# Cross-attention: the mixing with the folded value/output weights done for two batches at once, behind the key-context products

**Profiler page.** How to read it: one execution, slowest core, us unless ns; L and a number is a source line. 1 busy time by engine, 2 the same in 40 slices (tenths; PEclk the granted TensorE clock), 3 DMA queues, 4 the chain that set the end, 5 groups by cost and what they waited for, 6 DMA issues and landing times. The chain is left out here.

```text
span 1054.9 us, 23542 instructions
## 1 busy us (share of the span) xinstructions
PE 1006.7 (95%) x8276; PEld 749.4 (71%) x8276; DVE 742.5 (70%) x1407; ACT 567.1 (54%) x1175; POOL 451.4 (43%) x428
## 2 busy tenths in 40 slices
PE   6999999999978699999999999998999999999996
PEld 6888988888856466666666666665677777777774
DVE  4565466457558589999999999989565775685643
ACT  5433443343356477777777777775344344344333
POOL 3422342243254344555555545545345445454222
PEclk9999999999998899999999999999899999999999
DMA  8312211120113722122222222210000000000001
GB/s 246 73 42 41 60 29 50 40 60 20 22 40 88 232 51 50 50 55 59 65 50 50 50 50 50 50 30 0 2 1 16 5 20 20 0 20 20 1 21 40
DMA packets 47682, 49.24 MB, mean 47 GB/s; under 512 B 21792, under 2 KB 31776, under 8 KB 47648
## 3 DMA queue, kind: packets, MB, share of 16 engines
q1 hardware_dynamic: 47648, 48.78, 17.6%
HBM read 31.99 MB, written 4.19 MB: 34 GB/s over the span
## 5 line engine op out<-in xcount | busy, mean ns | idle before, releaser
L803 POOL TENSOR_TENSOR e<-e,q_inv 128x512 f32<-128x512 f32 x128 | 130.8, 1043 | 131.7 <-DVE q_inv L994 131.5
L1392 POOL TENSOR_TENSOR h_lo<-h,h_hi 128x256 f16<-128x256 f32 x112 | 77.3, 692 | 183.2 <-ACT h_hi L1438 182.2
L1181 PEld LDWEIGHTS ps_b<-ident,e 128*128 128x128 f32 x1024 | 116.8, 143 | 47.1 <-issue 21.6
L254 POOL TENSOR_TENSOR prob<-prob,neg_max 128x512 f32<-128x512 f32 x64 | 65.4, 1043 | 194.2 <-DVE neg_max L429 194.2
L1181 PE MATMUL ps_b<-ident,e 128*128 128x128 f32 x1024 | 137.1, 278 | 11.1 <-ACT ekT L877 10.3
L1434 ACT ACTIVATE gate<-ps_c 128x256 f32<-128x256 f32 x112 | 42.9, 383 | 173.7 <-PE ps_c L1614 173.6
L1539 DVE TENSOR_TENSOR h<-ps_c,gate 128x256 f32<-128x256 f32 x112 | 45.3, 405 | 102.8 <-ACT gate L1434 102.8
L1614 PE MATMUL ps_c<-x2T_hi,wg 128*128 128x256 f16 x448 | 105.2, 275 | 3.7 <-DVEq L1474 3.6
L1614 PE MATMUL ps_c<-x2T_lo,wg 128*128 128x256 f16 x448 | 105.1, 275 | 0.0
L1614 PE MATMUL ps_c<-x2T_lo,wu 128*128 128x256 f16 x448 | 104.6, 274 | 0.0
L1614 PE MATMUL ps_c<-x2T_hi,wu 128*128 128x256 f16 x448 | 104.6, 274 | 0.0
(11 more groups left out here) (198 smaller groups left out, 2477.5 us busy)
## 6 DMA issues: line engine op xcount, KB each, us to landing
c_raw<-in_ctx SPq DMA_DIRECT2D x32, 256.0 KB, 3.8
x_raw<-y SPq DMA_DIRECT2D x64, 128.0 KB, 2.3
xb<-in_x SPq DMA_DIRECT2D x8, 512.0 KB, 3.5
k_diag<-kT SPq DMA_DIRECT2D x64, 64.0 KB, 2.4
ctxT<-in_ctxT SPq DMA_DIRECT2D x32, 128.0 KB, 2.3
out<-result SPq DMA_DIRECT2D x8, 512.0 KB, 2.8
xT<-in_xT SPq DMA_DIRECT2D x7, 512.0 KB, 3.4
wg<-in_wgT SPq DMA_DIRECT2D x1, 1792.0 KB, 8.2
```

Source lines behind the costliest of these rows:

```text
L254: pool.tensor_tensor(scores, scores, neg_max[:, s, :].unsqueeze(2).broadcast_to([P, HC, L]), ALU.add).then_inc(shift_done, 1)
L803: pool.tensor_tensor(es, es, q_inv[:, n, b, :].unsqueeze(2).broadcast_to([P, XH, HW]), ALU.mult)\
L1181: ins = pe.transpose(t_bank(b)[:, P * r:P * r + P], e[:, slot, b, P * r:P * r + P], ident[:, :])
L1392: pool.tensor_tensor(h_lo[:, f, :], h[:, f % 2, :], h_hi[:, f, :], ALU.subtract).then_inc(h_ready, 1)
```

**Starting point.**

| | before |
|---|---|
| time, median of 3 | 1056.19 us (1056.12 to 1058.42) |
| profiled execution, time | 1056.72 us |
| profiled execution, span | 1054.9 us |
| granted TensorE clock, mean | 0.986 |
| busy, whole span | TensorE 95%, VectorE 70%, ScalarE 54%, GpSimd 43% |
| busy, 480 to 680 us (8 iterations of the cross-attention) | TensorE 199.43 us, VectorE 187.11 us, ScalarE 157.35 us, GpSimd 105.77 us of 200 us |

**Task.**

```python
qh = jax.nn.softmax(qh, axis=-2) * SCALE      # over the 64 dimensions of a head
kh = jax.nn.softmax(kh, axis=-1)              # over the 512 positions
context = jnp.einsum('bhdn,bhen->bhde', kh, vh)
out = jnp.einsum('bhde,bhdn->bhen', context, qh)
out = jnp.einsum('bcn,oc->bon', out.reshape(b, HIDDEN, -1), Wo) + bo[None, :, None]
```

**Change tried.**

`wvo` becomes block diagonal over the two batches: 128 rows by 128 columns for each head, the second batch's copy in the lower right block, zeros elsewhere (GpSimd writes the zeros at the program's start). One product per head then mixes both batches, with all 128 rows of the sums as weights. The products of `mix` follow `keys_ctx` of the same iteration directly; before, they stood in the next one, between two key projections. The last quarter of the key-context sums goes to the bank Y instead of G, and ScalarE copies the sums in two parts, three quarters and one.

```diff
-        self.wvo = sb("wvo", [P, XH, HW])
+        self.wvo = sb("wvo", [P, XH, 2 * HW])
...
+                pool.memset(cross.wvo[:, :, :], 0.0).then_inc(cross.wvo_zero, 1)
...
                     for odd in range(2):
-                        act.activation(cross.wvo[:, :, :].rearrange("p (j two) c -> p j two c", two=2)[:, :, odd, :],
-                                       S(odd)[:, 0:DC * HW].rearrange("p (j c) -> p j c", c=HW),
-                                       ACT.Copy, scale=HW ** -0.5).then_inc(cross.wvo_ready, 1)
+                        for b in range(2):
+                            rows = slice(HW * b, HW * b + HW)
+                            own = cross.wvo[rows, :, HW * b:HW * b + HW].rearrange("p (j two) c -> p j two c", two=2)[:, :, odd, :]
+                            act.activation(own, S(odd)[rows, 0:DC * HW].rearrange("p (j c) -> p j c", c=HW), ACT.Copy,
+                                           scale=HW ** -0.5).then_inc(cross.wvo_ready, 1)
...
-        m_bank = (G, Y)
+        G_late = Y[:, 0:P]
+        m_bank = G.rearrange("p (j b c) -> p j b c", b=2, c=HW)
...
                 def copy_g(i):
-                    act.wait_ge(g_done, i + 1)
-                    act.activation(gT[:, :], G, ACT.Copy).then_inc(gT_ready, 1)
+                    act.wait_ge(g_done, 2 * i + 1)
+                    act.activation(gT[:, 0:P * (DC - 1)], G[:, 0:P * (DC - 1)], ACT.Copy).then_inc(gT_ready, 1)
+                    act.wait_ge(g_done, 2 * i + 2)
+                    act.activation(gT[:, P * (DC - 1):], G_late, ACT.Copy).then_inc(gT_ready, 1)
...
                         copy_q(i - 1, 1, (1,))
-                        copy_g(i - 1)
                     exp_k(i, 0)
...
                         split_x(i + 1)
+                    copy_g(i)
                     copy_q(i, 0)
...
                 def keys_ctx(i):
 
                     pe.wait_ge(ctxT_in, 32 * i + 32)
-                    for first_j, end_j in ((0, DC - 1), (DC - 1, DC)):
+                    pe.wait_ge(y_ready, i + 1)
+                    pe.sem_inc(waited, 1)
+                    for first_j, end_j, bank in ((0, DC - 1, G[:, 0:P * (DC - 1)]), (DC - 1, DC, G_late)):
...
                 def mix(i):
-                    pe.wait_ge(gT_ready, i + 1)
-                    pe.wait_ge(y_ready, i + 1)
-                    pe.sem_inc(waited, 1)
-                    for b in range(2):
-                        rows = slice(HW * b, HW * b + HW)
-                        for h in range(XH):
-                            half = h % 2
-                            ins = pe.matmul(m_bank[b][HW * half:HW * half + HW, HW * (h // 2):HW * (h // 2) + HW],
-                                            gT[rows, HW * h:HW * h + HW], wvo[rows, h, :], start=True, stop=True)
-                        ins.then_inc(m_done, 1)
+
+                    for h in range(XH):
+                        if h == 0:
+                            pe.wait_ge(gT_ready, 2 * i + 1)
+                        if h == XH - 2:
+                            pe.wait_ge(gT_ready, 2 * i + 2)
+                        half = h % 2
+                        ins = pe.matmul(m_bank[HW * half:HW * half + HW, h // 2, :, :], gT[:, HW * h:HW * h + HW],
+                                        wvo[:, h, :].rearrange("p (b c) -> p b c", b=2), start=True, stop=True)
+                    ins.then_inc(m_done, 1)
...
                         transpose_q(i - 1, 2)
-                        mix(i - 1)
                     project_k(i, 2)
...
                     keys_ctx(i)
+                    mix(i)
                     transpose_q(i, 0)
```

More of the change, by code:

```diff
@@ L45, in __init__ @@
         self.c_raw, self.c_split = sb("c_raw", [P, 2, D]), sb("c_split", [P, 2, D], F32R)
-        self.wvo = sb("wvo", [P, XH, HW])
+        self.wvo = sb("wvo", [P, XH, 2 * HW])
+        self.wvo_zero = sem("wvo_zero")
         self.wvo_done, self.wvo_ready = sem("wvo_done"), sem("wvo_ready")
@@ L373, in copy_wvo @@
                     act.wait_ge(cross.wvo_done, 1)
+                    act.wait_ge(cross.wvo_zero, 1)
                     for odd in range(2):
-                        act.activation(cross.wvo[:, :, :].rearrange("p (j two) c -> p j two c", two=2)[:, :, odd, :],
-                                       S(odd)[:, 0:DC * HW].rearrange("p (j c) -> p j c", c=HW),
-                                       ACT.Copy, scale=HW ** -0.5).then_inc(cross.wvo_ready, 1)
+                        for b in range(2):
[3 more added lines that the diff above has]
+                                           scale=HW ** -0.5).then_inc(cross.wvo_ready, 1)
                 attention(0, True, False)
@@ L767, in load_next @@
                     load_x(i + 1)
-                    sp.wait_ge(g_done, i + 1)
+                    sp.wait_ge(g_done, 2 * i + 2)
                     sp.sem_inc(sp_waited, 1)
@@ L944, in _ @@
                 copy_q(PAIRS - 1, 1, (1,))
-                copy_g(PAIRS - 1)
                 act.wait_ge(p_done, 16 * PAIRS)
@@ L1005, in fold_sums @@
                 def fold_sums(i):
-                    dve.wait_ge(m_done, 2 * i + 2)
+                    dve.wait_ge(m_done, i + 1)
                     dve.wait_ge(kinv_done, i + 1)
                     for b in range(2):
-                        dve.tensor_tensor(m[:, b, :, :], m_bank[b][:, 0:DC * HW].rearrange("p (j c) -> p j c", c=HW),
+                        dve.tensor_tensor(m[:, b, :, :], m_bank[:, :, b, :],
                                           k_inv[:, b, :].unsqueeze(2).broadcast_to([P, DC, HW]), ALU.mult)\
@@ L1199, in keys_ctx @@
                             for b in range(2):
-                                ins = pe.matmul(G[HW * b:HW * b + HW, P * first_j:P * end_j]
-                                                .rearrange("p (j k) -> p j k", k=P),
+                                ins = pe.matmul(bank[HW * b:HW * b + HW, :].rearrange("p (j k) -> p j k", k=P),
                                                 ctxT[:, n, b, :], kT[:, first_j:end_j, b, n, :],
                                                 start=(n == 0), stop=(n == DC - 1))
-                    ins.then_inc(g_done, 1)
+                        ins.then_inc(g_done, 1)
                 def mix(i):
-                    pe.wait_ge(gT_ready, i + 1)
-                    pe.wait_ge(y_ready, i + 1)
-                    pe.sem_inc(waited, 1)
-                    for b in range(2):
-                        rows = slice(HW * b, HW * b + HW)
-                        for h in range(XH):
-                            half = h % 2
-                            ins = pe.matmul(m_bank[b][HW * half:HW * half + HW, HW * (h // 2):HW * (h // 2) + HW],
-                                            gT[rows, HW * h:HW * h + HW], wvo[rows, h, :], start=True, stop=True)
-                        ins.then_inc(m_done, 1)
+                    for h in range(XH):
[7 more added lines that the diff above has]
+                    ins.then_inc(m_done, 1)
                 def output(i):
@@ L1277, in _ @@
                 transpose_q(PAIRS - 1, 2)
-                mix(PAIRS - 1)
                 transpose_q(PAIRS - 1, 3)
```

**Predicted.** TensorE was taken as nearly always busy, except one stretch per iteration paced by VectorE and GpSimd. Added 0.87 us less some 0.08, 15 to 16 times, gave +12 us, copies perhaps 0.5 more; predicted 1068 us, between 1061 and 1072.

**After the run.** The edit cost 0.84% of the run time.

| | before | after |
|---|---|---|
| time, median of 8 | 1057.99 us (1056.12 to 1058.92) | 1067.2 us (1061.46 to 1069.6) |
| ratio | | 1.0084, 95% interval 1.0067 to 1.0101 |
| profiled execution, time | 1056.72 us | 1069.23 us |
| profiled execution, span | 1054.9 us | 1067.4 us |
| granted TensorE clock, mean | 0.986 | 0.978 |

The change makes the kernel slower by 0.67 to 1.01%. The period is the distance from one iteration's first key-context product to the next one's. From the first of them to the last the profiles took 380.84 us before and 387.07 us after: +6.2 us. The other +6.3 us of the span lie outside, 5.2 of them ahead of the loop.

A forecast was written before the change was run, and what follows sets the result against it.

The forecast's parts named there:

- the main term: Mixing added between key-context products and next key projection: +0.87 us less some 0.08, 15 to 16 times, +12 us.
- The old place is free: Between key projections, VectorE's and GpSimd's chains hide the mixing; without it TensorE comes 1.1 us earlier and waits 1.1 longer.
- the 0.08 us that the forecast took off for the old place: Saving per iteration expected from removing the old mixing between the key projections: some 0.08 us.
- What is added: Behind the key-context products: 16 instructions of 64 weight and 128 moving columns, about 0.87 us.
- no wait for the sums: Behind the key-context products: ScalarE copies the first 384 columns while the last part runs, so TensorE does not wait.
- The added time delays VectorE's chain in full: Ahead of the next key projection: the added 0.87 us delays the start of VectorE's chain, which has 0.31 us idle ahead.
- the wide weights: At the stage's start: four smaller copies of the mixed weights instead of two cost perhaps 0.5 us more.
- The loop's sum: Over the cross-attention iterations: +0.87 us less some 0.08 us, 15 to 16 times, +12 us.

**Why the prediction came out as it did.**

The forecast was 1068 us, slower, for the reason that the mixing left a place where it cost nothing and went to one where it delays the loop. Measured: 1067.2 us. The direction and the two places were judged rightly; the size of the main term was not, because one step of the mechanism was wrong, and part of the agreement in the total is luck: some 2 us of the 9.2 come from elsewhere.

**Main cause.** The change is slower because the mixing now stands on TensorE between the key-context products and the next pair's first key projection. With the mixing put back between the second and third key projections, in its new form, the kernel took 1058.91 us (1.0011 of before, 0.9992 to 1.0029), and the loop's period went from 25.00 to 24.77 us, against 24.68 before. Behind the key-context products the mixing adds 0.88 us to TensorE's path; VectorE was 0.56 us late there, so 0.32 us of it lengthen each iteration. No run had the old 32 narrow instructions in the new place, so what the place alone would cost in the old form is not measured.

**The old place is free: right.** It was argued that VectorE's and GpSimd's chains set when the fourth query transposes can start, so that taking the mixing away only lengthens a wait. After the change that wait was 0.98 us instead of 0.21, 0.77 us longer where 1.1 was forecast. With the 16 products of every iteration simply left out, the period was 24.67 us and with them 24.68, so the 0.08 us that the forecast took off for the old place were 0.01.

**What is added: right in size.** The forecast was 0.87 us in the new place, worked out from the key-context products' last part, and no wait for the sums. The trace shows 0.88 us more on TensorE there (4.48 instead of 3.60 us), and both copies of the sums done ahead of their use. (The 0.87 fits the spacing of those weight loads; 16/14 of the 0.80 us that 14 of them took would be 0.91.)

**The added time delays VectorE's chain in full: wrong.** The forecast took +0.79 us for each iteration; the period grew by 0.32 us. The failed step was the reading of VectorE's 0.31 us of idle time ahead of the key maxima as time in which it waits for the projection. The row named TensorE as releaser, but the idle time is 0.31 us in four kernels in which the projection had begun 1.10 to 1.53 us before, and it is gone in the last iteration, ahead of which VectorE's loop does not jump back. In the two kernels in which VectorE really waits, the maxima come 0.74 us after the projection's start. VectorE was still at the previous queries' sums when the projection was there. It works without a pause from 563.34 us, 0.4 of an iteration earlier, so the stretch that goes by its pace was longer than the one forecast.

How much of the 0.88 us this hides is set by the instruction for which VectorE is least late. For the maxima that is 0.70 us (1.44 less 0.74). For the copy of the transposed queries behind them it is 0.56 us: the copy started 2.65 us after the projection's start before and 2.09 us after the change, when it waits for the query transposes that TensorE does behind the projection. 0.88 less 0.56 us makes the 0.32 us, and from the copy on both kernels take 17.57 us to the next key-context products. Two runs confirm that it is a threshold: with four of the eight heads' products in the new place the period was 24.78 us, 0.01 more than with none there, and with all of them done twice there it was 25.88 us, the full 0.88 us more.

The new form has a price of its own only in the old place, 0.09 us of period. The trace shows VectorE's second query sum starting 0.20 us after the reciprocal ahead of it (578.71 to 578.91, after the change) instead of 0.12 (569.51 to 569.63, before). Why is open; it is not the wide weights, since with them alone the period was 24.67 us. This delay makes VectorE later for the copy (2.74 us with the form in the old place), which is why going from there to the new place added only 0.23 us. It does not add to the 0.32 us, as VectorE waits for TensorE behind it.

**The loop's sum: +12 us forecast, about +7 us measured.** Between the first and the last key-context products +6.2 us: 12 middle intervals gave 0.32 us each, while the second gave 0.87 us (24.13 to 25.00), the last 0.64 us (24.30 to 24.94) and the first 0.92 us (36.21 to 37.13), with the clock halved in part of it in both traces. The 0.92 us are no measure of the change: the first interval took 35.00 to 35.37 us in the five other kernels, and 35.04 us with the mixing done twice. In the second VectorE's backlog has not built up (the maxima there come 0.74 us after the projection before the change too), and nearly all that is added counts. Behind the last key-context products the last pair's mixing adds 0.87 us (13.57 instead of 12.70 us to its output products). That is 7.1 us, with the uncertain 0.92 in it.

**The rest of the 9.2 us.** Not the wide weights, for which up to 0.5 us were forecast: alone they gave 1057.17 us, 0.9997 of before. The likely remainder is TensorE's clock. The mean granted clock of an execution ranged from 0.977 to 0.987 in the 8 timed runs of the changed kernel, mean 0.981, and from 0.979 to 0.987 in 23 of the kernel before, mean 0.983. In both kernels the time follows it, while with half of the products in each place it hardly did (10 runs). A straight line through each of the two sets gives 1064.6 us after and 1057.8 us before at a clock of 0.983, a difference of 6.8 us, with an uncertainty of about 1 us, an estimate from the scatter about the lines; that agrees with the 7.1 us. That the remaining 2 us come from the clock is thus argued from the runs' spread, not shown. Whether the change itself brings the lower clock is open; its first stage does not, as the three kernels with the wide weights and the mixing wholly or half in the old place had mean clocks of 0.983 and 0.984. Where in the profile the clock was half, these windows show, first before, then after:

```profile
core 0: us, PE busy (x) PEld busy (x) DVE busy (x) ACT busy (x) POOL busy (x), PEclk, DMA share, GB/s
20.00:34.00 14.00, 10.55 (x75) 7.43 (x74) 10.10 (x18) 5.10 (x10) 3.32 (x3) 1.00 0.71 150
298.00:314.00 16.00, 10.86 (x107) 8.03 (x106) 5.67 (x14) 5.54 (x9) 10.63 (x13) 1.00 0.02 6
314.00:332.00 18.00, 12.53 (x49) 9.46 (x48) 13.43 (x30) 12.40 (x27) 4.87 (x3) 0.72 0.35 83
```

```profile
core 0: us, PE busy (x) PEld busy (x) DVE busy (x) ACT busy (x) POOL busy (x), PEclk, DMA share, GB/s
20.00:34.00 14.00, 10.17 (x61) 7.00 (x59) 8.29 (x15) 3.70 (x8) 2.46 (x3) 0.88 0.73 151
298.00:314.00 16.00, 13.11 (x126) 10.17 (x127) 4.22 (x9) 6.74 (x14) 11.90 (x9) 0.68 0.01 2
314.00:332.00 18.00, 10.80 (x40) 7.23 (x39) 10.35 (x26) 10.15 (x22) 3.12 (x7) 0.89 0.31 74
```

The column PEclk falls to 0.88 at 20 to 34 us and to 0.68 at 298 to 314 us after the change, where it was 1.00 before; at 314 to 332 us it is 0.89 against 0.72 before, which gives back part of that. These stretches lie in the first stage, and the kernel with half of the mixing in each place, whose first stage is that of the changed kernel, ran 20 to 34 us at 1.00 and had its first key-context products at 334.23 us, 0.4 us ahead of the kernel before.

**What to carry to other kernels.**

Work on the busiest-looking engine is worth something only outside the stretches that another engine paces; before moving it, look for a consumer that is already late, and measure the lateness as the distance from producer to consumer less the distance in a kernel where the consumer surely waits. Do so for each of the consumer's next few instructions: the smallest lateness is how much can be added in front of them for nothing (0.56 us here, though the first instruction was 0.70 us late), and beyond it every microsecond counts. An idle time with a named releaser is no proof of waiting: it is one only if it grows and shrinks with the releaser. An iteration that runs outside the loop, such as the last one here, shows what the loop's own jump costs.

**What the runs showed of the hardware.**

- VectorE's idle time ahead of the first instruction of a loop iteration stayed at 0.31 us whether its data had been on the way for 1.10 or for 1.53 us, with TensorE or nothing at all as the named releaser, and it was 0 in the last iteration, which stands behind the loop. It is the cost of the loop's jump back at that point of its program. The Trainium skill (Advanced Engine Details and Errata, Control Flow Timing) gives about 108 ns for a compare-and-branch; the 14 such records of VectorE's loop last 0.050 to 0.074 us, less than that, while the whole jump costs 0.31 us.
- 16 instructions of 64 weight columns and 128 moving columns cost 0.88 us behind others of the same tile mode, and 1.02 us between instructions of full width; the 32 half-as-wide ones of the kernel before took 0.91 us there.
- The same first stage ended up to 5 us apart in different executions, with the granted clock at half in other places each time: the first key-context products came between 334.19 and 339.82 us over seven profiles of seven kernels, and times of one kernel differed by up to 8 us. A single pair of profiles (12.5 us apart here) overstated a change whose loop took 6.2 us more.
